# Top-16 stage: counting the reached candidates on VectorE and GpSimd instead of on VectorE alone

## The edit

The comparison is cut into four pieces of two rows each, which VectorE does in the picks of quarters 4 to 7 of the following unit (for the last unit, after its last pick). GpSimd multiplies the mark of the last of each 8 candidates by 17 and adds the 128 marks of each row up in halving steps: 1 product of 128 elements, 6 sums of 512 down to 16, and a last one of 8, for each unit. The reductions on VectorE go.

```diff
+        levels = int(math.log2(few)) - 1
-        full = normed[:, 9 * units:9 * units + 8]
+        seventeen = normed[:, N - few:N]
...
+            @block.gpsimd
+            def _(pool):
+                def halve(width, u):
+                    half = width // 2
+                    return pool.tensor_tensor(reached[:, :, 0:half], reached[:, :, 0:half], reached[:, :, half:width], ALU.add)
+
+                eighths = seventeen.rearrange("p (r c) -> p r c", r=8)
+                pool.memset(seventeen, float(TOPK + 1)).then_inc(halved, 1)
+                pool.wait_ge(halved, 1)
+                for u in range(units):
+                    k = 1 + (levels + 1) * u
+                    pool.wait_ge(counted, 4 * (u + 1))
+                    last = reached[:, :, 7::8]
+                    pool.tensor_tensor(last, last, eighths, ALU.mult).then_inc(halved, 1)
+                    for level in range(levels):
+                        pool.wait_ge(halved, k + 1 + level)
+                        halve(few >> level, u).then_inc(halved, 1)
+                    pool.wait_ge(halved, k + 1 + levels)
+                    pool.tensor_tensor(counts[:, 8 * u:8 * u + 8], reached[:, :, 0], reached[:, :, 1], ALU.add) \
+                        .then_inc(summed, 1)
...
+                    if u >= 1 and 4 <= c < 8:
+                        dve.wait_ge(bounded, 24 * u)
+                        count_reached(u - 1, slice(2 * c - 8, 2 * c - 6))
                     if n == all_quarters - 1:
                         for k in range(3):
                             bound(n // 4, k)
+                        for k in range(4):
+                            count_reached(u, slice(2 * k, 2 * k + 2))
...
                             split_bounds(u)
-                            count_reached(u)
...
-                def count_reached(u):
-                    k, of = 4 * u, counts[:, 8 * u:8 * u + 8]
+                def count_reached(u, tiles_):
                     if u >= 1:
-                        dve.wait_ge(counted, k)
-                    bound_ = top[:, u % 2, :, TOPK - 1:TOPK].to_broadcast([P, 8, few])
-                    dve.tensor_tensor(reached, candidates[:, u % 2, :, :], bound_, ALU.is_ge).then_inc(counted, 1)
-                    dve.wait_ge(counted, k + 1)
-                    dve.tensor_reduce(of, reached, AX.X, ALU.add).then_inc(counted, 1)
-                    dve.tensor_reduce(full, reached[:, :, 7::8], AX.X, ALU.max).then_inc(counted, 1)
-                    dve.wait_ge(counted, k + 3)
-                    dve.scalar_tensor_tensor(of, full, float(TOPK), of, ALU.mult, ALU.add).then_inc(counted, 1)
+                        dve.wait_ge(summed, u)
+                    bound_ = top[:, u % 2, tiles_, TOPK - 1:TOPK].to_broadcast([P, 2, few])
+                    dve.tensor_tensor(reached[:, tiles_, :], candidates[:, u % 2, tiles_, :], bound_, ALU.is_ge) \
+                        .then_inc(counted, 1)
...
-                dve.wait_ge(counted, 4 * units)
+                dve.wait_ge(summed, units)
```

More of the change, by code:

```diff
@@ L16 @@
+import math
 import numpy as np
@@ L1200, in top_attention @@
          neg_turned, rows_ready, o_copied, o_turned, inverted, normalised, all_turned, most_done,
-         most_turned) = [s.take() for _ in range(21)]
+         halved, summed, most_turned) = [s.take() for _ in range(23)]
         units = PAIR * GROUPS
```

## The program it belongs to

```python
q = (h @ w_q + b_q).reshape(B, L, H, D)                 # B 4, L 256, H 16 heads, D 8
kv = (ctx @ w_kv + b_kv).reshape(B, Lc, 2, H, D)        # Lc 1601
scores = jnp.einsum('bqhd,bkhd->bhqk', q, k) / jnp.sqrt(jnp.float32(D))
top_s, top_i = jax.lax.top_k(scores, TOPK)              # TOPK 16
attn = jax.nn.softmax(top_s, axis=-1)
vg = jnp.take_along_axis(v_bh[:, :, None, :, :], top_i[..., None], axis=3)
o = jnp.einsum('bhqk,bhqkd->bqhd', attn, vg).reshape(B, L, C)
return o @ w_co + b_co
```

## The kernel as it stood

| | |
|---|---|
| median of 3 runs | 2356.93 us (2353.64 to 2359.74) |
| profiled execution | 2350.97 us, span 2348.7 us |
| TensorE busy | 2102.7 us (90%) |
| VectorE busy | 1575.8 us (67%) |
| ScalarE busy | 1308.0 us (56%) |
| GpSimd busy | 137.2 us (6%), 131 instructions |

### Its profile

How to read it: one execution, slowest core, us unless ns; L and a number is a source line. 1 busy time by engine, 2 the same in 40 slices (tenths; PEclk the granted TensorE clock), 3 DMA queues, 4 the chain that set the end, 5 groups by cost and what they waited for, 6 DMA issues and landing times. The chain is left out here.

```text
span 2348.7 us, 42241 instructions
## 1 busy us (share of the span) xinstructions
PE 2102.7 (90%) x15756; PEld 981.8 (42%) x15810; DVE 1575.8 (67%) x4767; ACT 1308.0 (56%) x2668; POOL 137.2 (6%) x131
## 2 busy tenths in 40 slices
PE   7988999889999898888879889998899998988887
PEld 5543444443444443333345434444434444433333
DVE  5265884557772569999533668746587724799995
ACT  1344577353776526788413436763547665177774
POOL 1002000030000100000000120000300002000000
PEclk9999999999999899999899999999999998999889
DMA  3002220002200020110010031100032000101100
GB/s 159 1 1 46 41 43 2 29 18 48 49 18 1 10 40 14 23 30 17 2 39 0 2 64 33 33 2 29 17 52 45 17 1 18 32 17 28 24 16 7
DMA packets 14340, 62.81 MB, mean 27 GB/s; under 512 B 5664, under 2 KB 5792, under 8 KB 11040
## 3 DMA queue, kind: packets, MB, share of 16 engines
q1 hardware_dynamic: 14112, 59.86, 11.9%
HBM read 14.47 MB, written 0.52 MB: 6 GB/s over the span
## 5 line engine op out<-in xcount | busy, mean ns | idle before, releaser
L1020 DVE TENSOR_REDUCE maxima<-ps 128x1 f32<-128x801 f32 (+3 forms) x656 | 579.6, 920 | 137.6 <-PE ps L871 96.4
L1152 ACT ACTIVATE shared<-ps 128x512 f32<-128x512 f32 (+1 forms) x960 | 521.3, 597 | 206.5 <-PE ps L918 204.8
L1380 DVE MAX8 ctx<-ps 128x8 f32<-128x100 f32 (+1 forms) x2048 | 381.6, 253 | 28.4 <-PE ps L1273 27.0
L310 PE MATMUL ps<-ident 128*128 128x512 bf16 x1060 | 299.7, 395 | 16.2 <-issue 8.7
L1508 ACT ACTIVATE shared<-ps 128x512 f32<-128x512 f32 (+1 forms) x416 | 247.5, 601 | 67.3 <-PE ps L1309 48.8
L937 PE MATMUL ps<-shared,values 128*32 128x256 f32 (+1 forms) x3328 | 267.7, 394 | 0.0
L918 PE MATMUL ps<-q_stack,k_room 99*128 99x256 bf16 (+1 forms) x1504 | 236.5, 278 | 3.2 <-ACT shared L1152 1.3
L1495 ACT ACTIVATE shared<-ps 128x512 bf16<-128x512 f32 (+1 forms) x344 | 205.9, 599 | 36.4 <-PE ps L1300 36.3
L1273 PE MATMUL ps<-k_room,q_stack 96*128 96x400 bf16 (+1 forms) x512 | 167.4, 352 | 50.1 <-DVE ctx L1380 49.5
L871 PE MATMUL ps<-k_room,q_stack 96*128 96x512 bf16 (+2 forms) x768 | 189.5, 335 | 5.6 <-DVE maxima L1020 2.7
L918 PEld LDWEIGHTS ps<-q_stack,k_room 99*128 99x128 bf16 (+1 forms) x1504 | 111.2, 99 | 179.0 <-ACT shared L1152 113.8
(11 more groups left out here) (255 smaller groups left out, 2660.5 us busy)
## 6 DMA issues: line engine op xcount, KB each, us to landing
k_room<-k_room SPq DMA_DIRECT2D x80, 300.2 KB
k_room<-k_parts SPq DMA_DIRECT2D x120, 100.1 KB
weights<-in_weights SPq DMA_DIRECT2D x1, 5187.0 KB, 17.5
shared<-shared SPq DMA_DIRECT2D x16, 300.2 KB
ctx<-in_ctx SPq DMA_DIRECT2D x2, 1601.0 KB, 6.9
shared<-in_rope SPq DMA_DIRECT2D x2, 1601.0 KB, 6.8
q_stack<-neg_rows SPq DMA_DIRECT2D x192, 3.0 KB
shared<-k_parts SPq DMA_DIRECT2D x24, 100.1 KB
```

What stands on the lines that cost most here:

```text
L310: pe.matmul(ps[:, bank, :], ident16[:, :], ident16[:, :].unsqueeze(1).to_broadcast([P, 4, P]), start=True, stop=True)
L1020: dve.tensor_reduce(dst, src, AX.X, ALU.max).then_inc(max_done, 1)
L1152: e = act.activation(probs[n % 4][0:rows, 2 * hp:2 * hp + 2, :], src, ACT.Exp, scale=SCALE)
L1380: m = dve.max(candidates[:, u % 2, r, at:at + 8], ps[:, n % 3, k:QUARTERS[quarter][1]:pieces])
```

## Measured

Run time went down by 2.4%.

The kernel after takes 2301.98 us (median of 4, 2296.98 to 2302.80) against 2357.05 us before: ratio 0.9763, 95% interval 0.9744 to 0.9781. That is 55 us less. 40 us were forecast, and the time lies 1 us under the range.

What follows compares the result with a forecast made beforehand. VectorE was taken to bound the top-16 stage, interrupted once per unit by the count. 24 us of VectorE work plus 19 us of stalls made 43 us, cut to 40 for ScalarE: 2317 us predicted, range 2303 to 2336 us.

Steps and rivals of the forecast that it cites:

- VectorE sets the pace, TensorE stands still behind the count and VectorE waits afterwards: Top-16 stage: VectorE counts 2.88 us per unit, TensorE stands still 3.63 us, VectorE then waits 12.0 us over six counts.
- VectorE's own work shrinks by 1.5 us per unit, 24 us in 16 units: Count on VectorE: reductions and combining step leave, four comparisons take 1.4 us; gain about 1.5 us per unit, 24 us.
- Of VectorE's waits behind TensorE's stops, counted as 24 us in all, 0.8 come back, 19 us: VectorE's waits after the count, 2.0 us six times in each of two passes: spreading the pieces recovers 0.8 of them, 19 us.
- ScalarE, nearly full between stops, takes 3 us off the gain: ScalarE, at 0.5 us per operation nearly full between stops, takes a little off the 43 us sum, leaving 40 us.
- GpSimd's 3.5 us per unit off the path: Sums moved to GpSimd: 1144 elements in eight steps, 3.5 us per unit in some 33 us, off the path.
- The other side, VectorE standing still whenever GpSimd works on the same memory: VectorE would pay 3.5 us per unit for 1.5 gained, 32 us more, 2389 us; little weight, slower given 0.03.

## Looking back

### Why the forecast had the direction right and fell short

**The main cause.** The count of candidates that reach the bound used to hold VectorE for 2.88 us at one place per unit (one of the 8 pieces of work of a pass), right behind another 1.1 us of bound arithmetic. TensorE, which may only be three score banks ahead of VectorE's picks, stopped for 3.63 us, its clock was at half (granted 0.50) over the next 4 us or so, and VectorE then waited for scores. With pieces of 0.41 us at four separate places the longest such stop is 0.9 us and the clock stays at full speed. The clock alone accounts for more than half of the 55 us: with the count left as it was and 24 products that nothing reads put into each of TensorE's stops behind it, the kernel took 2322.54 instead of 2354.68 us, 32 us less. VectorE's shorter work accounts for the rest: from that kernel to the kernel after, the stretch of picks falls from 243.5 to 232.7 us per pass, 21.6 us in two, and another 3.2 us lie between the last pick and the tail of the stage, the last part, in which VectorE joins in the weighting (5.2 us per pass before, 3.6 us after).

**VectorE sets the pace, TensorE stands still behind the count and VectorE waits afterwards (right as far as it went).** In the kernel after, VectorE is busy 231.38 of 233.00 us of the picks. Why VectorE waits behind a stop the forecast did not say: it noted the slow first product (0.51 us) and named no cause. The low clock is the cause, by the run above.

**VectorE's own work shrinks by 1.5 us per unit, 24 us in 16 units (right).** Four pieces delay the picks by 1.3 us instead of 2.88 us, 1.6 us per unit; measured over both passes 21.6 + 3.2 = 24.8 us.

**Of VectorE's waits behind TensorE's stops, counted as 24 us in all, 0.8 come back, 19 us (the step that failed, by size).** They gave 32.4 us, twice the fall of the stretch of picks from 259.7 to 243.5 us when TensorE was kept busy in the stops. The waits of the kernel before over one whole pass (total us, times, longest us):

```profile
PE ps L1273 <- DVE ctx L1380: 24.7, 7, 3.6
...
DVE ctx L1380 <- PE ps L1273: 13.5, 20, 1.3
```

and the picks of one pass, before and with TensorE kept busy (stretch, length, busy us of PE, PEld, DVE, ACT, POOL, then PEclk and DMA):

```profile
853.70:1113.70 260.00, 227.78 (x1576) 99.20 (x1605) 244.77 (x1351) 180.54 (x358) 0.00 (x0) 0.92 0.12 24
```

```profile
858.70:1102.50 243.80, 230.25 (x1742) 111.99 (x1773) 241.70 (x1352) 178.75 (x358) 0.00 (x0) 1.00 0.13 26
```

Three things made the term too small. All of the waits behind stops came back, not 0.8 (VectorE's picks waited for TensorE 27.0 us in all before and 1.8 us after, which lie ahead of the first pick of each pass). The stops were seven per pass, not six: the forecast read a stretch that began after the first stop. And the idle time in the table of waits is not the whole price of a wait: VectorE's instructions overlap their neighbours by about 0.09 us, and one that waits has no neighbour to overlap. Over the picks of a pass VectorE was, in the kernel before, busy 244.77 us and idle 15.2 us; with TensorE kept busy, and the same instructions, it was busy 241.70 us and idle 2.1 us. So the low clock cost 13.1 us per pass in idle time and 3.1 us in busy time for the same instructions. Lost overlap, 19 waits behind stops at 0.09 us, would be 1.7 us of the latter; where the other 1.4 us sit stays open.

**ScalarE, nearly full between stops, takes 3 us off the gain (wrong).** It is nearly full: busy 179.72 of the 202.9 us of the picks that follow the first bound in the kernel after. But in that time VectorE waits for neither it nor TensorE, so it cost nothing there; the deduction had no row behind it.

**GpSimd's 3.5 us per unit off the path (right, the size low).** Its eight steps, each of which waits for the one before, take 4.5 us, and then it has 25 us to spare.

**The other side, VectorE standing still whenever GpSimd works on the same memory (did not come).** Four picks take 0.76 us beside GpSimd's sums and 0.77 us without them.

The account adds up: 24.8 us for VectorE's work and 32.4 us for the clock, less 0.6 us in the tail (0.3 us per pass longer), are 56.6 us; the stage became 28.3 and 28.1 us shorter in the two passes, and the medians differ by 55 us. As the start of the first stage alone moves by up to 6.5 us between profiles, the agreement with the medians holds only to a few us. Whether GpSimd is needed was also measured: with all the counting left on VectorE but spread over seven places the kernel took 2325.57 us, so spreading alone gives 29 us, and the rest came only with the sums off VectorE. The cut into four pieces is not the only way to save the clock: with one whole comparison at the old place, the sums on GpSimd and 12 products that nothing reads in each stop the kernel took 2292.23 us, 0.4% below the kernel after; about half of this lies in the stage.

What stays open: why the first stage begins up to 6.5 us earlier or later from kernel to kernel.

### What to carry to other kernels

When a side job interrupts the engine that sets the pace, look past its own length: find how far the producer may run ahead, how long it then stops, and read its granted clock behind the stop. Through the clock a stop of TensorE cost 2.3 us here (32.4 us over 14 stops), on top of the 2.88 us of the count itself. Shorter, separate interruptions or a few unused products in the stop took that price away; the cheapest test is the second, since it leaves everything else alone. Count such a loss from the period of the loop or the busy and idle time together, not from the idle time in the table of waits alone.

### What was unexpected of the hardware

In the kernel with one comparison at the old place and the sums on GpSimd, stops of TensorE of 1.81 to 1.89 us were each followed by a low clock (after one of them granted 0.69 from 1.5 to 5.5 us behind its end), though not at once: the first product after it took 0.34 us, as at full speed, and only later ones were slow. Stops of 1.37 us (once), 1.01 us (with TensorE kept busy before them) and 0.9 us were not followed by one. After the 3.63 us stop of the kernel before the first product was slow already (0.51 us). And TensorE doing more work, 24 products that nothing reads in each of 14 stops, made the whole kernel 1.4% faster.
